# Two gate/up stages after the last convolution, another expert for GpSimd, two pairs of banks and a new order for the routed tiles

## The diff under test

Gate/up stages 4 and 5 of group G - 2 leave their places behind the last two convolutions; stage 4 and the two halves of stage 5 now stand between the end of the last convolution, the two pairs of transposes and the first down product. GpSimd splits expert 2 instead of expert 1, and ScalarE makes its pieces behind the first two gated stages of the last group, instead of before and after the scores. Two loads of ScalarE's function tables are asked for by small activations. Routed tiles use banks 0, 1 and 2, 3 in turn, and a tile's gate/up products wait for the gated product of two tiles before. The tile table puts the empty tiles first. Two of the loads of expert 5 are issued between the stores of padding rows.

The core of the diff:

```diff
         early = {1: 3 * EX_W, 2: 4 * EX_W, 4: 5 * EX_W}
-        order = [0, 2, 1] + list(range(3, E))
+        pool_expert = 2
...
-            return SH_PIECES + order.index(e) * EX_PARTS + c + 1
+            return SH_PIECES + e * EX_PARTS + c + 1
...
-            return EX_PARTS * (e if e > 1 else 1)
+            return EX_PARTS * (e + 1 if e < pool_expert else e)
...
-        split_after = (0, 2, 3, 1, 2, 2)
+        split_after = (0, 0, 3, 3, 2, 2)
...
         first_bank = bank[4:4 + Q]
+        turned_bank = bank[5]
+        def tile_bank(slot, half):
+            return bank[2 * (slot % 2) + half][:, 0:FF]
...
             sp.wait_ge(mix_done, H)
+            load_expert(1)
             load_expert(2)
-            load_expert(1)
             sp.wait_ge(outT_ready, Q * G)
...
                 sp.dma_start(pair_words[bass.ds(r, P), SLOT], table0[0:P, :]).then_inc(pads_sent, 16)
-            load_expert(5)
+                if e in (3, 5):
+                    load_expert(5, e - 3, e - 2)
...
             for c in range(EX_PARTS):
-                expert_low(1, c)
+                expert_low(pool_expert, c)
             send_rows(G - 1)
...
-            def gate_up(g, m, banks=(GATE, UP), ahead=0):
-                pe.wait_ge(hm_done, SM * g + m + 1 - ahead)
-                if g > 0:
-                    pe.wait_ge(base_ready, Q * g)
-                else:
-                    pe.wait_ge(shared_l, m + 1)
-                for half, dst in enumerate(banks[0:1] if half_tile(m) else banks):
+            def gate_up(g, m, banks=(GATE, UP), ahead=0, halves=(0, 1)):
+                if halves[0] == 0:
+                    pe.wait_ge(hm_done, SM * g + m + 1 - ahead)
+                    if g > 0:
+                        pe.wait_ge(base_ready, Q * g)
+                    else:
+                        pe.wait_ge(shared_l, m + 1)
+                for half in halves[0:1] if half_tile(m) else halves:
+                    dst = banks[half]
                     def weights(lb):
...
                     last = split_products(dst, weights, lambda lb: (xfh[:, lb, :], xfl[:, lb, :]), LB)
-                last.then_inc(gu_ready, 1)
+                if half_tile(m) or halves[-1] == 1:
+                    last.then_inc(gu_ready, 1)
...
                         skip_sum(g + 1, 2 * h - 2 * HG + 5)
-                    gate_up(g - 1, h - 2)
+                        gate_up(g - 1, h - 2)
+            gate_up(G - 2, SM - 2)
             mix_out(G - 1, range(0, 2))
+            gate_up(G - 2, SM - 1, halves=(0,))
+            mix_out(G - 1, range(2, Q))
+            gate_up(G - 2, SM - 1, halves=(1,))
             down(G - 2, 0)
-            mix_out(G - 1, range(2, Q))
             down(G - 2, 1)
...
                 pe.wait_ge(rows_in[slot], 16 * n)
-                if not isinstance(t, int) or t > 0:
-                    pe.wait_ge(r_hm, t)
+                if not isinstance(t, int) or t > 1:
+                    pe.wait_ge(r_hm, t - 1)
                 for half in range(2):
                     last = split_products(
-                        bank[half][:, 0:FF],
+                        tile_bank(slot, half),
                         lambda lb: (xg[slot][:, lb, :], xg[slot][:, LB + lb, :]),
...
+            def load_sigmoid(g):
+                nc.scalar.activation(unused[:, 2 * g:2 * g + 1], ident[:, 0:1], ACT.Sigmoid)
+            def load_silu(g):
+                nc.scalar.activation(unused[:, 2 * g + 1:2 * g + 2], ident[:, 0:1], ACT.Silu)
             def scores(g):
...
             expert(0, 0)
+            gated(G - 2, SM - 2)
+            expert(0, 1, 2)
             gated(G - 2, SM - 1)
-            expert(0, 1, 2)
             feed_norm(G - 1)
             expert(0, 3)
-            expert(2)
-            expert_for_pool(1, 0)
-            expert_for_pool(1, 1)
+            expert(1)
+            load_sigmoid(G - 1)
             scores(G - 1)
-            expert_for_pool(1, 2)
-            expert_for_pool(1, 3)
+            load_silu(G - 1)
             gates = (GATE, bank[0])
...
                 gated(G - 1, m, gates[m % 2])
+                if m < 2:
+                    expert_for_pool(pool_expert, 2 * m)
+                    expert_for_pool(pool_expert, 2 * m + 1)
                 for e, c in pieces_after[m]:
...
-            def tile_silu(t):
+            def tile_silu(t, slot):
                 act.wait_ge(r_gate, t + 1)
-                nc.scalar.activation(silu[:, 0:FF], bank[0][:, 0:FF], ACT.Silu, scale=1 / WS).then_inc(r_silu, 1)
+                nc.scalar.activation(silu[:, 0:FF], tile_bank(slot, 0), ACT.Silu, scale=1 / WS).then_inc(r_silu, 1)
...
                 link(nc.vector.tensor_tensor_scan(n_end[:], ones[0:1, 0:E], n_f[:], 0.0, ALU.mult, ALU.add))
+                link(nc.vector.scalar_tensor_tensor(out=t_no[:], in0=tile_no, scalar=float(-TILES),
+                                                    in1=n_end[:, E - 1:E].to_broadcast([1, SLOTS]), op0=ALU.add, op1=ALU.add))
                 shape = [1, SLOTS, E]
-                link(nc.vector.tensor_tensor(past[:], tile_no[:, :, None].to_broadcast(shape),
-                                             n_end[:, None, :].to_broadcast(shape), ALU.is_ge))
+                link(nc.vector.tensor_tensor(past[:], t_no[:, :, None].to_broadcast(shape),
+                                             n_end[:, None, :].to_broadcast(shape), ALU.is_ge),
+                     nc.vector.tensor_scalar(t_empty[:], t_no[:], 0.0, float(E * EROWS), ALU.is_lt, ALU.mult),
+                     nc.vector.tensor_scalar(tile_prev[:], tile_no, 1.0, None, ALU.add))
                 link(nc.vector.tensor_tensor(past_n[:], past[:], n_f[:, None, :].to_broadcast(shape), ALU.mult),
-                     nc.vector.tensor_reduce(t_exp[:], past[:], AX_X, ALU.add))
+                     nc.vector.tensor_reduce(t_exp[:], past[:], AX_X, ALU.add),
+                     nc.vector.tensor_tensor(t_no[:], t_no[:], t_empty[:], ALU.add),
+                     nc.vector.tensor_scalar(tile_prev[:], tile_prev[:], 1, None, ALU.arith_shift_right))
                 link(nc.vector.tensor_reduce(t_start, past_n[:], AX_X, ALU.add),
-                     nc.vector.scalar_tensor_tensor(out=t_row[:], in0=t_exp[:], scalar=float(EROWS // P), in1=tile_no,
-                                                    op0=ALU.mult, op1=ALU.add))
+                     nc.vector.scalar_tensor_tensor(out=t_row[:], in0=t_exp[:], scalar=float(EROWS // P), in1=t_no[:],
+                                                    op0=ALU.mult, op1=ALU.add),
+                     nc.vector.tensor_tensor(t_empty[:], t_empty[:], t_exp[:], ALU.add))
                 link(nc.vector.tensor_tensor(t_row[:], t_row[:], t_start, ALU.subtract),
-                     nc.vector.tensor_scalar(tile_w[:], t_exp[:], float(E - 1), float(2 * EX_W), ALU.min, ALU.mult))
-                link(nc.vector.tensor_scalar(t_start, t_exp[:], float(E - 1), None, ALU.min),
-                     nc.vector.tensor_scalar(tile_prev[:], tile_no, 1.0, None, ALU.add))
+                     nc.vector.tensor_scalar(tile_w[:], t_exp[:], float(E - 1), float(2 * EX_W), ALU.min, ALU.mult),
+                     nc.vector.tensor_scalar(tile_need[:], t_exp[:], 2.0, float(E - 1), ALU.max, ALU.min))
                 follows = slice(1, SLOTS)
-                link(nc.vector.tensor_scalar(tile_need[:], t_start, 1.0, float(EX_PARTS), ALU.max, ALU.mult),
-                     nc.vector.tensor_tensor(t_exp[:, follows], t_exp[:, follows], t_start[:, 0:SLOTS - 1], ALU.is_equal),
-                     nc.vector.tensor_scalar(tile_prev[:], tile_prev[:], 1, None, ALU.arith_shift_right))
-                link(nc.vector.tensor_copy(t_start, tile_prev[:]))
+                link(nc.vector.tensor_scalar(tile_need[:], tile_need[:], float(EX_PARTS), None, ALU.mult),
+                     nc.vector.tensor_tensor(t_exp[:, follows], t_exp[:, follows], t_empty[:, 0:SLOTS - 1], ALU.is_equal),
+                     nc.vector.tensor_copy(t_start, tile_prev[:]))
                 link(nc.vector.tensor_tensor(t_start[:, follows], t_start[:, follows], t_exp[:, follows], ALU.subtract))
...
                         skip_term(g + 1, 2 * h - 2 * HG + 5)
-                    gated(g - 1, h - 2)
+                    if g < G - 1 or h < HG - 2:
+                        gated(g - 1, h - 2)
                     if g == 1 and h == 3:
...
                         skip_product(g + 1, 2 * h - 2 * HG + 7)
+            gated(G - 2, SM - 2)
             mixed(G - 1)
+            gated(G - 2, SM - 1)
+            mixed_shift(G - 1)
+            expert(0, 2)
+            feed_low(G - 1, range(0, 1))
             add_shared(G - 2, 0)
-            mixed_shift(G - 1)
+            feed_low(G - 1, range(1, 2))
             add_shared(G - 2, 1)
-            feed_low(G - 1, range(0, 1))
-            expert(0, 2)
-            feed_low(G - 1, range(1, 3))
+            feed_low(G - 1, range(2, Q))
+            expert(0, 3)
```

(44 more changed lines are left out.)

## The computation

```python
x = x + xattn(layernorm(x), k, bias, ctx, ctx, 8)     # causal convolution of length 512, per head
h = layernorm(x)                                       # T = 2048 tokens of 512
scores = sigmoid(h @ gate_w.T)
topk_w, topk_idx = top_k(scores, 2)
topk_w = topk_w / (topk_w.sum(-1) + 1e-20) * 2.5
shared_out = silu(h @ shared_wg.T) * (h @ shared_wu.T) @ shared_wd.T        # 704 hidden
he = silu(einsum('td,efd->etf', h, exp_wg)) * einsum('td,efd->etf', h, exp_wu)   # 352 hidden each
all_out = einsum('etf,edf->etd', he, exp_wd)
routed_out = (topk_w[..., None] * all_out[topk_idx, arange(T)[:, None]]).sum(1)
return x + shared_out + routed_out
```

## Baseline

| | before |
|---|---|
| median of 3 runs | 744.47 us (744.45 to 751.73) |
| the profiled execution | 746.23 us, span 744.4 us, mean granted clock 0.966 |
| TensorE (PE) busy | 659.4 us (89%) |
| VectorE (DVE) busy | 438.8 us (59%) |
| GpSimd (POOL) busy | 362.5 us (49%) |
| ScalarE (ACT) busy | 294.6 us (40%) |
| TensorE busy from 400 to 440 us | 39.44 of 40 us |
| TensorE busy from 440 to 460, 460 to 480, 480 to 500, 500 to 520 us | 17.18, 18.44, 18.89, 13.84 of 20 us |
| TensorE busy from 560 to 700 us | all of it |

### One profiled run, no edit

The page is one execution under the profiler, slowest core; times in us unless marked ns, Lnnn a source line. Parts: engine busy times, 40 slices in busy tenths (PEclk is TensorE's granted clock), DMA queues, the critical chain, the costliest instruction groups (busy, mean ns, idle before and its releaser), DMA issues.

```text
span 744.4 us, 11508 instructions
## 1 busy us (share of the span) xinstructions
PE 659.4 (89%) x3425; PEld 326.9 (44%) x3426; DVE 438.8 (59%) x714; ACT 294.6 (40%) x366; POOL 362.5 (49%) x296
## 2 busy tenths in 40 slices
PE   2779768889899889999999998996999999999991
PEld 1334333344344335344434443443555555555550
DVE  3799769695987676997588586775421221212210
ACT  3437558443233453233441158633432232232320
POOL 0799998765672844681947006500132323223222
PEclk9999989899999999999999998998999999999997
DMA  8943324302325610224202389578998888888843
GB/s 218 258 100 99 89 83 92 77 14 71 110 105 111 145 27 18 86 72 81 61 22 98 126 298 311 216 242 250 146 133 134 130 127 134 128 128 139 130 65 42
DMA packets 131668, 91.53 MB, mean 123 GB/s; under 512 B 98144, under 2 KB 111968, under 8 KB 131104
## 3 DMA queue, kind: packets, MB, share of 16 engines
q1 hardware_dynamic: 123312, 71.26, 39.0%
q0 software_dynamic: 8176, 18.75, 14.6%
q10 hardware_dynamic: 144, 1.05, 0.3%
HBM read 44.22 MB, written 25.65 MB: 94 GB/s over the span
## 4 chain that ended last, share of the span: by engine, by line
PE 43%; DVE 20%; POOL 13%; ACT 10%; DMA 6%; issue 5%; SPq 3%; POOLq 0%; DVEq 0%; ACTq 0%
PE banks L778 13%; PE banks L780 13%; PE banks L779 13%; POOL arena L639 7%; POOL arena L654 3%; DMA x_tok<-in_x 3%; DVE mixT L1374 2%; DVE arena L1367 2%; POOL arena L683 2%; DVE stats L1380 2%; DVE arena L1543 2%; DVE hm L1505 1%; DMA out<-xf,ids 1%; ACT banks L1118 1%; ACT arena L1150 1%
## 5 line engine op out<-in xcount | busy, mean ns | idle before, releaser
L639 POOL TENSOR_TENSOR arena<-arena 128x512 f32<-128x512 f32 x124 | 142.2, 1179 | 70.7 <-ACT arena L1103 35.8
L741 POOL DMA_INDIRECT out<-xf,ids x39 | 61.2, 1569 | 194.8 <-DMA out<-xf,ids 142.4
L778 PE MATMUL banks<-arena 128*128 128x512 f16 x320 | 124.2, 388 | 21.8 <-DVE arena L1367 7.3
L779 PE MATMUL banks<-arena 128*128 128x512 f16 x320 | 124.1, 388 | 0.0
L780 PE MATMUL banks<-arena 128*128 128x512 f16 x320 | 124.1, 388 | 0.0
L778 PE MATMUL banks<-arena,normed 128*128 x312 | 98.5, 316 | 5.6 <-DVE hm L1695 5.6
L780 PE MATMUL banks<-arena,normed 128*128 x312 | 98.4, 316 | 0.0
L779 PE MATMUL banks<-arena,normed 128*128 x312 | 98.4, 316 | 0.0
L1367 DVE TENSOR_TENSOR arena<-banks,arena 128x512 f32<-128x512 f32 x128 | 81.3, 683 | 26.0 <-PE banks L780 25.6
L1061 ACT ACTIVATE arena<-arena 128x2048 f16<-128x2048 f32 x31 | 59.1, 1908 | 90.2 <-POOL arena L639 90.2
L1693 DVE SCALAR_TENSOR_TENSOR hm<-banks,silu 128x256 f32<-128x256 f32 x39 | 16.5, 424 | 130.2 <-PE banks L780 119.1
(11 more groups left out here) (182 smaller groups left out, 1055.5 us busy)
## 6 DMA issues: line engine op xcount, KB each, us to landing
arena<-split_filters SPq DMA_DIRECT2D x31, 256.0 KB, 3.4
arena<-in_expert_w SPq DMA_DIRECT2D x12, 544.0 KB, 7.8
stages<-in_expert_w SPq DMA_DIRECT2D x10, 544.0 KB, 4.8
arena<-in_ctx SPq DMA_DIRECT2D x8, 512.0 KB, 7.4
arena<-in_ctx_hidden SPq DMA_DIRECT2D x3, 1024.0 KB, 6.7
out<-x_tok SPq DMA_DIRECT2D x6, 512.0 KB, 6.2
x_tok<-in_expert_w SPq DMA_DIRECT2D x5, 544.0 KB, 6.0
mixT<-in_expert_w SPq DMA_DIRECT2D x5, 544.0 KB, 7.4
```

What stands on the lines that cost most here:

```text
L639: nc.gpsimd.tensor_tensor(kv[s % 2][:, lb * COLS:(lb + 1) * COLS].rearrange("p (b j i) -> p b j i", i=NH, j=NH), v[:, a, None, :].to_broad ...
L741: nc.gpsimd.indirect_dma_start(out=out, out_offset=bass.IndirectOffsetOnAxis(ap=ids[slot][:, 0:1], axis=0), in_=yg[slot], in_offset=None, ...
L778: nc.tensor.matmul(dst, wh, xh, start=(k == 0), stop=False)
L779: nc.tensor.matmul(dst, wh, xl, start=False, stop=False)
```

## Measured

The edit hardly moved the run time (-0.46%).

| | before | after |
|---|---|---|
| median | 745.36 us (12 runs) | 741.36 us (12 runs) |
| ratio | 1 | 0.9954, 95% interval 0.9933 to 0.9976 |
| the profiled execution | 746.23 us, span 744.4 us | 744.3 us, span 742.5 us |
| scores (ScalarE) start | 454.96 us | 449.91 us |
| tile table ends (VectorE) | 492.53 us | 493.27 us |

A forecast was written before the change was run, and what follows sets the result against it. TensorE was taken to set the pace, busy throughout the routed tiles, so only the stretch before the first routed down product could gain: 2.8 + 2.4 + 1.5 (shorter waits behind ScalarE) - 0.7 = 6.0 us off, 738.5 us, range 733 to 744.

The forecast's parts named there:

- another order of equal tiles: Routed tiles: TensorE is busy for all of 560 to 700 us, so reordering equal tiles cannot shorten that stage; no gain credited.
- The earlier gate/up stages: Last convolution to transposes: 5.3 us of gate/up matmuls move behind the convolution, so mixing, normalising and turning end earlier.
- 6 were forecast: Mixing, normalising and turning the rows should end some 6 us earlier, with TensorE's own work before the logits unchanged.
- 2.8 us for TensorE's idle time ahead of the logits: Before the logits: TensorE's idle 2.82 us there is taken away, counted as 2.8 us off.
- 2.4 us for the slow matmuls behind them: Behind the logits: a dozen matmuls at 0.42 us each in place of 0.22 probably run at full speed, 2.4 us off.
- that lead, 6.0 us in the sum: Whole kernel: savings before the first routed down product, less the tile table's cost, take 6.0 us off the time.
- 0.7 was taken off: Tile table: its longer code was expected to cost 0.7 us, deducted from the gain.
- its slower case: ScalarE blocks on expert 3's loads, GpSimd sends late, TensorE idles some 10 us before tiles: 748 us; over 1% slower 0.09.
- The second pair of banks: Routed tiles: tile 0's 4.65 us wait for its gated product disappears, but nothing is credited, as TensorE is busy throughout.
- TensorE would idle ahead of the first down product instead: First down product needs the turned hidden rows, transfer starting at 513.93 and taking 5.60 us, so TensorE waits there.

## Looking back

### Why the prediction was right in direction and wrong in its reasons

**The main cause of the measured outcome is the new tile table, which puts the empty tiles first; the forecast counted it as worth nothing.** It said that another order of equal tiles cannot shorten the routed stage, because TensorE is busy throughout. That holds for TensorE's stage and misses what follows it. Empty tiles all add to the same spare rows; the tile table lets an add leave before the one in front has landed only when both tiles are of the same expert, and, as its code reads, it never counts two empty tiles as such. With them at the end, the last adds left 5.5 us apart, each after the add before it had landed; with tiles of one expert at the end, as these data have it, they leave 3.1 us apart, at the pace of the last products, each behind ScalarE's result. From the last down product's start to the last add it went from 8.65 to 3.81 us. The new tile table alone, put into the kernel before, took 739.22 us against 744.63; the whole change without it took 747.66 us. Not tried was the old order with a table that lets the adds of empty tiles overlap.

**The earlier gate/up stages did much of what was said, up to the scores.** Normalising starts on ScalarE at 432.74 in place of 438.91, 6.2 us earlier, where 6 were forecast, and scores start 5.05 us earlier. But the two largest terms of the sum, 2.8 us for TensorE's idle time ahead of the logits and 2.4 us for the slow matmuls behind them, were moved more than won. TensorE now idles 2.61 us ahead of the older down products, eight slow matmuls behind that cost 1.7 us, and the logits come only 0.4 us earlier; at the end of the first gate/up stage behind them TensorE is 3.0 us ahead of before. The rest of the lead at the scores, some 4.6 us, is ScalarE, which stood behind pieces for GpSimd and a table load before.

**The step that failed is to carry that lead, 6.0 us in the sum, on to the end.** The lead on VectorE, from the rows of the two traces (a gated product is the one that follows a gate/up stage):

| VectorE starts | before | after | lead |
|---|---|---|---|
| pair table | 463.43 us | 457.88 us | 5.55 us |
| second gated product | 466.56 us | 463.11 us | 3.45 us |
| third | 471.35 us | 468.98 us | 2.37 us |
| fourth | 477.35 us | 475.38 us | 1.97 us |
| fifth | 480.94 us | 481.36 us | -0.42 us |
| end of the tile table | 492.53 us | 493.27 us | -0.74 us |

The pair table took 5.23 us in place of 3.13, as GpSimd split at the same time (2.1 us). Then VectorE waited 3.80 us for ScalarE, which was making expert 2's last two pieces. Before, VectorE split two pieces of its own in that place; now it splits them between the fourth and the fifth gated product, and there the last 2.4 us of the lead go. The tile table itself is 0.3 us longer, where 0.7 was taken off.

GpSimd became late as well. It splits expert 2's last two pieces from 466.54 us on, ahead of its first sending of rows, which starts at 471.46 in place of 466.94; the last rows land at 493.0, level with the tile table. So what the forecast told for its slower case, ScalarE's pieces between the gate stages, rows sent late and TensorE idle ahead of the down products (8.62 us, some 10 were said), came in good part. With the old tile table and all else changed the kernel took 747.66 us, near the 748 us of that case; how much of this is this path, and how much the slow products told of below, is open.

With the work left out in two steps the first down product moved: without GpSimd's split it started at 518.23 in place of 522.05, without ScalarE's pieces as well at 514.22, and the kernel took 738.95 and 736.48 us. How the second step's gain divides between VectorE's wait and GpSimd's later sending is not shown. Putting all of ScalarE's pieces earlier only let GpSimd run through the whole pair table, which then took 9.0 us, and the time was 744.37 us.

**The second pair of banks: right that it wins nothing; what it costs in the trace was not in the sum.** The forecast said that TensorE would idle ahead of the first down product instead; it did, 8.62 us. Before, the half-clock matmuls fell into tile 1, ahead of a further wait; now they stand behind the last wait. Nine at 0.43 in place of 0.22 us and seven at 0.29 in place of 0.15 make 1.9 + 1.0 = 2.9 us, and TensorE's last down product starts 3.0 us later. With one pair put back these matmuls ran at full clock and first to last down product took 205.70 us in place of 208.65; but the time, 741.83 us, could not be told from 741.36, so how much of this shows in the median is open.

So a forecast of 738.5 us lay near the measured 741.36 us by luck: 4.8 us won at the end that were not in the sum stood in for 6.0 us in the sum that did not last to the first down product.

### What to carry to other kernels

Padding work that all writes to one place can become a chain; here it cost 4.8 us at the end. With the new tile table alone, and the padding first, the stretch from the first to the last down product stayed as long (205.58 us, 205.92 before). Look at what releases the last transfers, and not only at the engine that is busy. A lead won early is worth something only at the next point where all engines meet: follow it row by row (here scores, pair table, gated products, tile table, first down product) and see who is moved into its way. Before giving GpSimd a split, look at what VectorE does in that stretch. Two long pieces of VectorE beside GpSimd's splits took 3.51 us in place of 2.48 before the change; the chain of tiny instructions that makes the pair table took 2.6 us with the splits left out, 5.2 us beside four of them and 9.0 us beside eight.

### What the runs showed of the hardware

Some of VectorE's small instructions grow to about the length of GpSimd's when both run: a 128x8 tensor_scalar took 1.26 us beside GpSimd's splits (1.18 us each) and 0.22 us where the splits were left out, a 128x8 cast 0.87 and 0.17 us, while the tensor_reduce between them took 0.22 us in both. This agrees with the Trainium skill, SBUF — State Buffer, "Who interferes with whom", by which the port pair that VectorE shares with GpSimd is held for a whole instruction; cast, tensor_scalar and instructions with two SBUF inputs can need it, and tensor_reduce on trn2 never does.

TensorE's granted clock fell while it idled ahead of the first down product, and the products behind it began at the lower level, 0.50 of full speed, that is 1.2 GHz. The stretches of the changed kernel (start and end, length, busy time of PE, PEld, DVE, ACT, POOL, then the clock, DMA share and GB/s):

```profile
514.00:518.00 4.00, 0.00 (x0) 0.00 (x0) 0.15 (x1) 0.00 (x0) 0.00 (x0) 0.96 0.98 333
518.00:522.00 4.00, 0.00 (x0) 0.00 (x0) 0.00 (x0) 0.01 (x1) 0.00 (x0) 0.50 1.19 261
522.00:526.00 4.00, 3.95 (x10) 1.55 (x11) 0.56 (x1) 0.51 (x1) 0.00 (x0) 0.50 0.99 227
```
